# A three-branch depthwise convolution with a gate: first row block in four pieces, warm-ups without a break, TensorE's side work placed anew, and the pooled means taken through the pointwise weights directly

## What was changed

Row block 0 comes in four pieces of 256 columns, three on SyncE's queue and one on ScalarE's, and its statistics are taken piece by piece. The taps (`pack_t`) are asked for after the first piece has landed. TensorE's warm-ups go on up to the group means, with two more behind them; the reach matmuls of block 0's part stand after the transposes. The statistics of row 5 move from ScalarE to VectorE, and the products of the second half from GpSimd to VectorE. Instead of multiplying w_pw by w_a1 ahead and applying the product, the channel means go through w_pw (`pool_branches`), then through w_a1. Most hooks move, and so does the order of the queues of ScalarE, GpSimd and VectorE; unit 3 is mixed without ScalarE's weighing.

```diff
-GROUPS = (range(0, 4), range(4, 8), range(8, 12), range(12, 16), range(16, 18))
+GROUPS = (range(0, 4), range(4, 8), range(8, 12), range(12, 15), range(15, 18))
-ACT_ROWS = (4, 5)
+ACT_ROWS = (4,)
+PIECE = PIX // 4
+UNWEIGHED = 3
...
 # sync
-            load_rows(0)
+            load_piece(sp, 0)
+            load_piece(sp, 1)
+            load_piece(sp, 3)
...
 # scalar
+            load_piece(nc.scalar, 2)
...
             zero_bands(1, 0)
+            act.wait_ge(piece_in[0], 16)
+            nc.scalar.dma_start(packs["pack_t"][0:TAP_ROWS, :], t["pack_t"][0:TAP_ROWS, :]).then_inc(taps_in, 16)
+            zero_bands(1, 1)
             act.wait_ge(taps_in, 16)
...
             place(0, 2)
+            place(0, 4)
             reach_part(0)
-            place(0, 4)
-            reach_part(1)
...
             place(2, 4)
-            evict(11)
             act.wait_ge(gate_dve, GATE_CLAMPED)
             nc.scalar.activation(gate[:, 2, :], gate[:, 1, :], ACT.Exp).then_inc(gate_act, 1)
+            evict(11)
...
             place(3, 4)
+            evict(14)
             evict(15)
+            weigh(1)
             add_bias(4)
-            weigh(1)
+            weigh(2)
             add_bias(5)
-            weigh(2)
-            weigh(3)
...
 # gpsimd
             middle(1)
-            products(1)
             scales(3)
+            add_bias(UNWEIGHED)
...
 # vector
+            def first_stats():
+                for n in range(PIX // PIECE):
+                    dve.wait_ge(piece_in[n], 16)
+                    last = nc.vector.bn_stats(bn_first[:, n, :], rows[:, 0, PIECE * n:PIECE * (n + 1)])
+                last.then_inc(bn_done, 1)
...
+            row_stats(5, (0,))
             variances(2)
+            row_stats(5, (1,))
             normalise(2)
             place(1, 3)
             normalise(3)
             row_stats(6)
             row_stats(7)
             aggregate(3)
-            place(2, 1)
             row_strips(1, DVE_STRIPPED)
-            column_strips(1, DVE_STRIPPED)
             negate_means(3)
             deviations(3)
+            column_strips(1, DVE_STRIPPED)
             product_sums(0)
-            place(2, 3)
             variances(3)
+            products(1)
...
+            dve.wait_ge(gate_pe, 2)
+            n = link(nc.vector.tensor_scalar(pooled[:, :], ps[:, GATE_BANK, 96:96 + BC], b_pw[:, 0:1], None, ALU.add))
...
-            after.append(mix_evicted(3))
+            mix_unweighed(UNWEIGHED)
+            add_weighed(1, after[1])
             mix_late(4)
-            add_weighed(1, after[1])
-            mix_late(5)
             add_weighed(2, after[2])
-            add_weighed(3, after[3])
...
 # tensor
-            keep_warm(8)
-            pe.wait_ge(half_in, 16)
-            keep_warm(1)
-            pe.wait_ge(rows_in[0], 16)
+            keep_warm(9)
+            for landed in piece_in:
+                pe.wait_ge(landed, 16)
             keep_warm(1)
             pe.wait_ge(group_step, 2)
             group_means(0)
-            reaches(0, (0, 1, 2))
+            keep_warm(2)
             pe.wait_ge(ident_set, 1)
             pe.wait_ge(xn_zeroed, 2)
             for g in range(NG):
                 turn(0, g)
-            reaches(0, (3, 4))
+            group_vars(0)
+            reaches(0, (0, 1, 2))
...
                 if at == (0, 0):
-                    group_vars(0)
-                if at == (0, 2):
-                    reaches(1, (5, 6, 7))
+                    reaches(0, (3, 4))
...
                 if at == (9, 2):
+                    group_means(3)
+                if at == (9, 3):
                     turn(2, 1)
-                if at == (9, 3):
-                    group_means(3)
                 if at == (10, 0):
+                    group_vars(3)
+                if at == (10, 1):
                     turn(2, 2)
-                if at == (10, 1):
-                    hidden_weights()
-                if at == (10, 2):
+                if at == (10, 3):
                     turn(2, 3)
-                if at == (10, 3):
-                    group_vars(3)
+                if at == (11, 0):
+                    gather_means()
                 if at == (11, 1):
                     turn(2, 4)
                 if at == (11, 3):
-                    gather_means()
-                if at == (12, 2):
+                    pool_branches()
+                if at == (12, 1):
                     hidden()
+                if at == (13, 1):
+                    logits()
+                if at == (13, 2):
+                    turn(3, 0)
...
-            def hidden_weights():
-                pe.wait_ge(gate_in, 16)
-                pe.wait_ge(scale_copied, 1)
-                for k in range(NK):
-                    nc.tensor.matmul(ps[:, GATE_BANK, 160 + k * NH:160 + (k + 1) * NH], wpw[:, k, :], wa1[:, :], start=True,
-                                     stop=True)
-                nc.tensor.matmul(ps[0:NH, GATE_BANK, 140:141], wa1[:, :], b_pw[:, :], start=True,
-                                 stop=True).then_inc(hid_weights, 1)
+            def pool_branches():
+                pe.wait_ge(gate_dve, GATE_MEANS)
+                for k in range(NK):
+                    last = nc.tensor.matmul(ps[:, GATE_BANK, 96:96 + BC], wpw[:, k, :], chan_means[:, k * BC:(k + 1) * BC],
+                                            start=(k == 0), stop=(k == NK - 1))
+                last.then_inc(gate_pe, 1)
+            def hidden():
+                pe.wait_ge(gate_dve, GATE_POOLED)
+                nc.tensor.matmul(ps[0:NH, GATE_BANK, 112:112 + BC], wa1[:, :], pooled[:, :], start=True,
+                                 stop=True).then_inc(gate_pe, 1)
```

More of the change, by code:

```diff
@@ L208, in build @@
         bn6 = sb("bn6", [P, NR, 2, 6])
+        bn_first = sb("bn_first", [P, PIX // PIECE, 6])
         junk = sb("junk", [P, 2, PIX], f16)
@@ L228, in build @@
         means = sb("means", [P, NR, NK, BC])
-        w_hid = sb("w_hid", [C, NK * NH])
-        b_hid = sb("b_hid", [NH, 1])
+        pooled = sb("pooled", [C, BC])
         chan_means = sb("chan_means", [C, NK * BC])
@@ L255, in branch @@
             return ps[:, bank:bank + n, k * P:(k + 1) * P]
-        rows_in = [sem(f"rows_in{r}") for r in range(NR)]
-        half_in = sem("half_in")
+        rows_in = {r: sem(f"rows_in{r}") for r in range(1, NR)}
+        piece_in = [sem(f"piece_in{n}") for n in range(PIX // PIECE)]
         taps_in = sem("taps_in")
@@ L318, in build @@
         weighed = sem("weighed")
-        x_biased = {u: sem(f"x_biased{u}") for u in range(EVICTED_UNITS, len(UNITS))}
+        x_biased = {u: sem(f"x_biased{u}") for u in range(UNWEIGHED, len(UNITS))}
         branch_added = sem("branch_added")
@@ L342, in wait_rows @@
             for r in rs:
-                if r in HALVED:
-                    engine.wait_ge(half_in, 16)
-                engine.wait_ge(rows_in[r], 16)
+                if r == 0:
+                    for landed in piece_in:
+                        engine.wait_ge(landed, 16)
+                else:
+                    engine.wait_ge(rows_in[r], 16)
         def place_group(engine, copy, group, g):
@@ L360, in place_group, with load_piece @@
             copy(xT[:, RC * group:RC * (group + 1), BC * slabs.start:BC * slabs.stop], src).then_inc(done, 1)
+        def load_piece(engine, n):
+            at = slice(PIECE * n, PIECE * (n + 1))
+            engine.dma_start(rows[:, 0, at], t["x_rows"][0, :, at]).then_inc(piece_in[n], 16)
         def store(engine, u):
@@ L371, in load_rows @@
             def load_rows(r):
[L372 to L376, removed]
+                sp.dma_start(rows[:, r, :], t["x_rows"][r, :, :]).then_inc(rows_in[r], 16)
             def load_bands(n):
@@ L411, in _ @@
             load_bands(7)
-            for u in range(EVICTED_UNITS):
-                sp.wait_ge(x_added, u + 1)
+            for n, u in enumerate((0, UNWEIGHED, 1)):
+                sp.wait_ge(x_added, n + 1)
                 store(sp, u)
-            for u in range(EVICTED_UNITS, len(UNITS)):
+            sp.wait_ge(mixed, 1)
+            store(sp, EVICTED_UNITS)
+            sp.wait_ge(x_added, EVICTED_UNITS)
+            store(sp, 2)
+            for u in range(EVICTED_UNITS + 1, len(UNITS)):
                 sp.wait_ge(mixed, u - EVICTED_UNITS + 1)
@@ L532, in _ @@
             evict(1)
+            reach_part(1)
             evict(2)
@@ L535, in _ @@
             evict(3)
+            evict(4)
+            place(1, 0)
             row_sums(0)
[L537 to L540, removed]
             evict(5)
             row_means()
+            place(1, 2)
+            row_squares(0)
             evict(6)
+            row_variances()
             place(1, 4)
-            row_squares(0)
             evict(7)
-            row_squares(1)
-            row_variances()
+            corners(1)
             place(2, 0)
             evict(8)
-            corners(1)
+            place(2, 1)
+            evict(9)
```

(90 more changed lines are left out.)

21 lines of the change are left out of this document (2 added, 19 removed).

## What the kernel has to compute

```python
def conv_ref(x, w3, b3, w5, b5, w7, b7, w_pw, b_pw, w_a1, b_a1, w_a2, b_a2):
    x3 = dwconv(x, w3, b3, 1)          # depthwise, 3x3, 5x5, 7x7
    x5 = dwconv(x, w5, b5, 2)
    x7 = dwconv(x, w7, b7, 3)
    x_out = einsum('bchw,oc->bohw', concatenate([x3, x5, x7], axis=1), w_pw) + b_pw
    g = mean(x_out, axis=(2, 3))
    h = mish(g @ w_a1.T + b_a1)        # 32 hidden values
    weights = softmax(h @ w_a2.T + b_a2, axis=1)
    return einsum('bk,bkchw->bchw', weights, stack([x3, x5, x7], axis=1))

# x: (32, 128, 32, 32) f32; gn: 32 groups of 4 channels, no affine part
out = x + conv_ref(gn(x), ...)
```

## Where the time went without the edit

| what | value |
|---|---|
| median of 2 timed runs | 74.15 us (72.22 and 76.08) |
| profiled execution's own time | 71.87 us |
| its span, slowest core | 70.1 us (cores 68.8 to 70.1) |
| granted TensorE clock | 1.000 on that core |
| busy: PE, DVE, ACT, POOL | 64.0, 46.7, 44.1, 26.6 us |
| chain that ended last | PE 85%, DVE 7%, issue 2%, POOL 2%, ACT 1% |
| bn_stats of 512 columns, each | 714 ns |
| weighing a channel (L501), adding a bias (L515), each | 437 ns, 348 ns |
| hidden weights on PE (L1035 and L1037) in the chain | 0.59 and 0.15 us |

### Profiler output for the unedited kernel

The page is one execution under the profiler, slowest core; times in us unless marked ns, Lnnn a source line. Parts: engine busy times, 40 slices in busy tenths (PEclk is TensorE's granted clock), DMA queues, the critical chain, the costliest instruction groups (busy, mean ns, idle before and its releaser), DMA issues.

```text
span 70.1 us, 1326 instructions; the slowest of 8 cores (68.8 to 70.1 us)
## 1 busy us (share of the span) xinstructions
PE 64.0 (91%) x416; PEld 61.4 (88%) x416; DVE 46.7 (67%) x113; ACT 44.1 (63%) x122; POOL 26.6 (38%) x58
## 2 busy tenths in 40 slices
PE   4999995999999999999967999999999999999910
PEld 4998994989999998989946989999999999999900
DVE  3976433874396549999452528994999369099980
ACT  5977136028688998995440316799999999950000
POOL 6795000396499779998750000930000000000000
PEclk9999999999999999999999999999999999999999
DMA  0799989999999899999965800028107950309631
GB/s 0 209 216 194 205 259 345 286 324 339 347 195 264 321 319 255 356 335 274 305 252 131 199 34 0 0 72 249 38 2 225 228 194 0 150 35 366 197 112 37
DMA packets 4822, 13.80 MB, mean 197 GB/s; under 512 B 880, under 2 KB 1360, under 8 KB 4560
## 3 DMA queue, kind: packets, MB, share of 16 engines
q1 hardware_dynamic: 4704, 13.65, 65.4%
q10 hardware_dynamic: 112, 0.08, 0.6%
HBM read 11.63 MB, written 2.10 MB: 196 GB/s over the span
## 4 chain that ended last, share of the span: by engine, by line
PE 85%; DVE 7%; issue 2%; POOL 2%; ACT 1%; DVEq 0%; POOLq 0%
PE ps L1152 56%; PE ps L1025 13%; PE ps L1161 7%; DVE x_own L914 5%; PE ps L1008 4%; PE ps L969 2%; POOL scale L616 1%; PE ps L1035 1%; ACT reach L439 1%; DVE xT L360 1%; DVE means L858 1%; PE ps L993 0%; PE ps L974 0%; PE ps L982 0%; PE ps L1050 0%
## 5 line engine op out<-in xcount | busy, mean ns | idle before, releaser
L1152 PE MATMUL ps<-bands,xT 128*128 128x192 f32 x256 | 47.6, 330 | 0.9 <-ACT xT L360 0.9
L1152 PEld LDWEIGHTS ps<-bands,xT 128*128 128x128 f32 x256 | 40.9, 189 | 1.3 <-ACT xT L360 1.3
L1025 PE MATMUL ps<-ident,xn 128*128 128x128 f32 x72 | 11.9, 301 | 0.0
L914 DVE SCALAR_TENSOR_TENSOR x_own<-ps,wt,x_own 128x512 f32<-128x512 f32 (+2 forms) x18 | 10.2, 572 | 2.3 <-PE ps L1152 1.7
L360 ACT COPY xT<-ps 128x512 f32<-128x512 f32 (+1 forms) x14 | 7.2, 522 | 6.4 <-PE ps L1025 6.1
L501 ACT ACTIVATE mix<-y_own,bmix,wt 128x64 f32<-128x64 f32 x32 | 10.9, 437 | 0.0
L1025 PEld LDWEIGHTS ps<-ident,xn 128*128 128x128 f32 x72 | 10.4, 160 | 0.3
L713 DVE BATCH_NORM_STATS2 bn<-rows 128x6 f32<-128x512 f32 x12 | 8.2, 714 | 1.3 <-DMA rows<-x_rows_dram 1.2
L914 DVE SCALAR_TENSOR_TENSOR x_own<-y_own,wt,x_own 128x512 f32<-128x512 f32 x8 | 6.8, 875 | 0.1
L616 POOL TENSOR_TENSOR scale<-var_eps,minus_half 128x1 f32<-128x1 f32 (+2 forms) x4 | 2.9, 717 | 9.9 <-DVE var_eps L742 9.9
L491 ACT ACTIVATE y_own<-ps,strip_scale 128x192 f32<-128x192 f32 x16 | 5.8, 421 | 0.9 <-PE ps L1152 0.8
(11 more groups left out here) (89 smaller groups left out, 58.7 us busy)
## 6 DMA issues: line engine op xcount, KB each, us to landing
rows<-x_rows_dram SPq DMA_DIRECT2D x7, 512.0 KB, 8.0
bands<-bands_dram SPq DMA_DIRECT2D x16, 168.0 KB, 4.1
bands<-bands_dram SPq DMA_DIRECT2D x16, 132.0 KB, 4.4
x_own<-x_tiles_dram SPq DMA_DIRECT2D x2, 1024.0 KB, 9.2
out_dram<-x_own SPq DMA_DIRECT2D x7, 256.0 KB, 2.8
rows<-x_rows_dram SPq DMA_DIRECT2D x2, 256.0 KB, 3.1
pack_g_sb<-pack_g_dram SPq DMA_DIRECT2D x1, 333.5 KB, 8.1
out_dram<-x_own SPq DMA_DIRECT2D x1, 128.0 KB, 1.7
```

The costliest lines, as they stand in the source:

```text
L914: return nc.vector.scalar_tensor_tensor(own, branch(u, k), wt[:, k:k + 1], own, ALU.mult, ALU.add)
L1025: last = nc.tensor.matmul(ps[:, bank, n * P:(n + 1) * P], xn[:, group, at:at + WIN], ident[:, :], start=True, stop=True, is_transpose=True)
L1152: ins = nc.tensor.matmul(out[:, half, :, :, :], xT[:, c, 2 * BC * role:2 * BC * role + P], rhs, start=(role == 0), stop=(role == 1))
```

## Forecast, written ahead of the run

TensorE was taken to set the end, filling 64.0 of 70.1 us. Start -0.9, hidden weights -0.6, gathering +0.1 and tail +0.2 summed to -1.2 us from 72.0: 70.8 us, range 69.4 to 72.3.

## Measured

Run time went down by 2.5%.

The changed kernel took 71.31 us (median of 11 runs, 70.03 to 71.40), the kernel before 73.80 us (median of 10, 72.06 to 80.43) on the same chips. The ratio is 0.975, with an interval of 0.966 to 0.985: 2.5% faster, and whether it is more than 2% is not settled.

What follows compares the result with a forecast made beforehand.

Steps and rivals of the forecast that it cites:

- the tail: Mixing of unit 4 to the end: later mixing uses up the slack before the banks of pair 24, +0.2 us.
- the first one: Whole kernel: TensorE sets the end; only waits of 0.88 and 0.95 us, removed work and row block 0's arrival can gain.
- The start: Up to the first convolution: at 11.2 instead of 12.39 us, with reach matmuls moved behind it, net -0.9 us.
- The earlier statistics: Row block 0's arrival: four quarter statistics leave one short one behind the last arrival, some 0.3 us less.
- The hidden weights: Middle: 0.75 us of hidden weights go, 0.11 us of the new hidden matmul comes, -0.6 us.
- The gathering's earlier hook: Middle: means hang on GpSimd's feature sums, shift about 1.5 us and no more; TensorE waits 1.0 us, +0.1.
- Middle and gate: Middle stretch: hidden weights -0.6 us and the wait at the gathering +0.1 us.

Runs made afterwards that it cites:

- the new start alone: Kernel before with row block 0 in four pieces, unbroken warm-ups, group_vars(0) and reach matmuls behind the transposes: 72.36 us, ratio 0.989.
- start and scale path: Kernel before with the new start, GpSimd's memset ahead of the first scale, variances(0) and spread_scale() ahead of row block 1's statistics: 72.24 us, ratio 0.986.

## Looking back

### Why the prediction was right about the time and wrong about its reasons

The forecast was 70.8 us, 1.2 us less, with a range of 69.4 to 72.3; 71.31 us and a ratio of 0.975 were measured. The direction and the range held, but the reckoning behind it was that of one core, core 3, and that core gained 0.50 us in the trace and not 1.2. That the kernel's time came near is luck: a cause that the forecast didn't have made up the difference on the other cores. Of its terms only the tail's small size was near.

**The main cause, that the prediction did not see.** TensorE stood 0.4 to 1.3 us on six of eight cores of the kernel before for a 16-column VectorE operation (`own_scale`) on the path to the first scale. A GpSimd memset of 1.38 us ran beside it and stretched it to 1.32 us. In front of it, the variances were queued behind the statistics of a row block that hadn't landed (a wait of 2.27 us on core 7). The change puts both out of the way, and on no core does TensorE wait there. On the median of the seven cores other than core 3 that wait was 0.85 us, and their last convolution ends 1.36 us earlier (64.95 instead of 66.31 us), so the larger part of what these cores gained is this wait, and most of the rest is the earlier start. Core 3, whose transposes took 3.61 us where the others' took 2.16, had no such wait, and its 0.50 us come from the start. With the memset moved alone the operation took 0.35 us, the wait was gone on all cores, and the cores with short transposes ended at 65.2 instead of 66.3 us by the medians. So the memset is shown as a cause. What the order of VectorE's queue adds is not shown apart, as it was changed only together with the memset. With the new start and this path together, and nothing else of the change, the best cores ended at 64.8 us; with the whole change the seven cores end at 64.6 to 65.7 us. The step of the prediction that failed was the first one: that the change can win only the waits of 0.88 and 0.95 us, the work taken off TensorE and the earlier arrival of row block 0. It was read from core 3 alone, whose first convolution came at 12.39 us when the others' came at 10.7 to 11.0, and which came so late to the scale that it had no such wait.

**The start, forecast as 0.9 us net.** Core 3 began to convolve 0.61 us earlier, not 1.19, and the median of the other cores moved from 10.88 to 10.26 us. The earlier statistics, forecast with 0.3 us, came on the other seven cores: their group means on TensorE moved from 6.21 to 5.87 us by the medians. On core 3 they went from 5.72 to 5.88 us; its `xn` and its transposes followed, and the transposes began at 7.30 us and not at 6.95. The taps are now asked for at 3.81 us instead of 1.03, and their copy on ScalarE, which was done by 5.8 us on every core, runs from 7.1 to 9.6 us, in front of the three copies of the transposes. On core 1 of the kernel after that takes the whole gain:

```profile
8.55 1.06 ACT L534 COPY lane_taps<-pack_t_sb 96x1024 f32<-96x1024 f32 x1 [2.81 <-DMA pack_t_sb<-pack_t_dram]
...
9.52 1.44 ACT L363 COPY xT<-ps 128x512 f32<-128x512 f32 x3
...
11.01 0.59 PE L1187 MATMUL ps<-bands,xT 128*128 128x192 f32 x2 [0.44 <-ACT xT L363]
```

That core began at 11.04 us before. And where the start did come earlier by itself, the scale path took much of it: with the new start alone a core convolved from 10.02 us and then stood 1.7 us, and the cores with short transposes began 0.7 us and ended 0.3 us earlier by the medians. The kernel still had a ratio of 0.989 (0.984 to 0.994). A core with long transposes has no wait at the scale, and there the start counts: it ended at 66.43 us with the new start alone, where core 3 had ended at 66.92.

**The hidden weights, forecast as 0.6 us.** They stood ahead of a wait for the means. With only this part of the change made, the stretch to the gathering shrank by 0.50 of the 0.75 us, as far as GpSimd's queue let the means come earlier, and the wait grew from 1.0 to 1.4 us. Behind the gathering the new matmuls cost 0.55 us. In the chain of core 3, six passes of 128 columns take 0.57 us where six of 32 columns took 0.28, and the second matmul takes 0.16; that is 0.45 us of it. The sum is nothing. Work taken away ahead of a wait is gained only as far as what the wait is for comes earlier.

**The gathering's earlier hook.** The wait of about 1.0 us that I expected was 1.4 us. The prediction had the means hang on GpSimd's feature sums. That is true of the kernel after and not of the one before: there, on core 3, the features ended at 33.29 us, and the means came at 36.67 behind GpSimd's scale, whose variances waited in VectorE's queue behind a copy of TensorE's own transposes. The change moved copies out of that queue's way. So the features ended 0.96 us earlier (32.33 us) and the gathering came 2.35 us earlier, where a shift of 1.5 us and no more was forecast. But it would be wrong to call the 1.4 us lost by the hook. With the gathering put back to its old place the wait vanished, and another of 0.9 us stood at pair 18, whose bank waits for an eviction that ScalarE's queue has behind the weighing; from first to last convolution it took 54.5 us by the median instead of 54.7. With the eviction of pair 11 put first the new wait was the same. From the spreading of the scale to the end the changed kernel needs 52.2 us and the one before 51.5; 0.6 us of that is reach matmuls that moved behind the spreading. Middle and gate together gave +0.1 us, where -0.5 was forecast.

**The tail, forecast as +0.2 us.** It was 0. Passes were 0.163 us each to the end, in both kernels.

**Why the sum came out near.** Take core 3, for which the terms were made. Its scale was spread 1.23 us earlier, 0.63 us of that is work moved behind, so the start gave 0.60 us instead of 0.9. Middle and gate cost 0.1 us instead of giving 0.5, and the tail cost nothing instead of 0.2. Together that is 0.50 us, as its last convolution shows, where 1.2 us were forecast. On the other seven cores the wait at the scale, which the forecast didn't have, filled the gap. Executions without a core at 69.4 us or over took 70.03 to 70.89 us, near the forecast 70.8; those with one took 71.2 to 71.4 us.

### What to carry to other kernels

Read the waits of every core before pricing a change, and not only those of the slowest: where they differ, the slowest core hides what the next slowest is held by, and a gain at the start is only kept up to the next thing that the clock on the wall, not TensorE, sets. Before counting a removed instruction as a gain, look whether the next wait on its engine is for another engine; if so, only what makes that other engine earlier counts. A tiny VectorE operation that takes as long as the GpSimd instruction beside it is worth a look at the order of GpSimd's queue. And when a kernel has a core that is late in some executions and not in others, compare executions of the same kind before reading a ratio.

### What the runs showed of the hardware that I hadn't expected

The 18 transpose passes of block 0 took 2.15 to 2.16 us on most cores and 3.2 to 4.1 us on the others: core 3 in both kernels, and one to four cores in each of the experiments' profiled executions. The timelines of TensorE in the kernel before, core 0 and then core 3:

```profile
7.40 2.15 PE L1025 MATMUL ps<-ident,xn 128*128 128x128 f32 x18
```

```profile
7.49 3.61 PE L1025 MATMUL ps<-ident,xn 128*128 128x128 f32 x18
```

The column of the granted clock shows 1.00 in these stretches on both cores, so it doesn't tell them apart; TensorE had run warm-ups from 1.05 to 5.7 or 5.9 us on both. The six reach passes just ahead of the transposes took 1.56 us on core 3 and 0.88 on core 0, the four just behind them 0.57 us on both, so the slow stretch of core 3 ends by about 10.9 us. The Trainium skill, page "TensorE: Matmul & The Clock Gate", section "Part 1: The HAM clock gate", says that the array's default state is throttled until activity releases it, and that the same kernel shows differing numbers of slow matmuls from run to run. The durations could come of a late release on these cores, but the granted clock of 1.00 doesn't show one, so the cause stays open. Two more warm-ups and no break before the group means did not prevent it: one core of eight had it before, one after, and three with start and scale path. The price is 1.5 us at the first convolution (12.39 against a median of 10.88 before, 11.78 against 10.26 after), and since the wait at the scale is gone it reaches the end of the kernel almost whole: core 3 ended 1.8 us behind core 7 after (66.42 and 64.61), 0.3 us before (66.92 and 66.62). What decides which core has it stays open.
